# Placing the attention keys from the context's transpose, in a fused cross-attention and mixture-of-experts kernel

## The chip, the cores and the metric

The kernel runs on one core of a Trainium2 chip. The metric is the device time of one execution in microseconds (us). Besides the timed runs there is one profiled execution, with a trace of every instruction.

## The reference

The input `x` and the context `ctx` are 16 batches of 128 tokens by 128 features. One attention layer with 16 heads of 8 features and two softmaxes is followed by a feed-forward layer with 8 experts, of which each token uses two. Cut to what matters:

```python
def xattn(q, k, v, wq1, wk1, wq2, wk2, wv, wo, gain):   # k and v are both ctx
    qh, kh, vh = (t.reshape(B, S, h, hd) for t in (q, k, v))
    q1, k1 = einsum('bshd,hed->bshe', qh, wq1), einsum('bshd,hed->bshe', kh, wk1)
    q2, k2 = einsum('bshd,hed->bshe', qh, wq2), einsum('bshd,hed->bshe', kh, wk2)
    vp = einsum('bshd,hed->bshe', vh, wv)
    s1 = einsum('bshe,bthe->bhst', q1, k1) / sqrt(hd)
    s2 = einsum('bshe,bthe->bhst', q2, k2) / sqrt(hd)
    attn = softmax(s1) - gain * softmax(s2)
    o = einsum('bhst,bthe->bshe', attn, vp)
    return normalise_each_head(o).reshape(B, S, D) @ wo.T

x = x + xattn(layernorm(x), ctx, ctx, ...)
x = x + ffn(layernorm(x), gate_w, w1s, w2s)             # top 2 of 8 experts
```

## The kernel before

The order of the work is written out by hand: every engine has its own program, with waits on semaphores (`wait_ge`), and nothing is reordered. The attention stage goes through the 16 batches in software pipelining. The weights of queries and keys are folded into one matrix, so the keys enter the scores as the context itself, and the queries as `u`, the projected input.

**Keys.** Scores are matmuls in the type float32r, and exactness comes from splitting a number into a rounded high part and a low remainder. The stationary layout `k_p[u]` (three buffers, `LIVE`) holds for a batch, for each of four groups `g` of heads and each of four heads `q` in a group, a block of 32 partitions: 8 rows high part, 8 rows low part, 8 rows high part again, one row of ones, 7 rows of zeros. The rows outside a head's own block are zero, so that one matmul gives four heads side by side. It is made in these steps. `split_keys(b)` on POOL writes `ctx_b` (a copy of the batch, for the value projection) and `ctx_x` (high, low, high, ones, zeros along the free dimension). `turn_keys(b)` on TensorE transposes `ctx_x` in four pieces into PSUM (`p_k`). `keep_keys(b)` on ScalarE copies them to `k_t`. `place_keys(b)` on SP's queue issues four DMAs of 64 KB, one per `q`, from `k_t` into `k_p`.

**Context and values.** `turn_x(b)` on TensorE transposes the normalised input `xn` and `ctx_b`; `keep_xt(b)` on ScalarE copies both transposes to `xt`; `project(b)` multiplies the first half with the folded query weights and the second half with the value weights `v_w`. `split_q` on VectorE and `copy_q` on POOL make `u_x`, and `turn_q` transposes it.

**Scores.** `score_max(b, u, k)` for k = 0 to 7 computes scores with queries as the stationary operand, and VectorE finds their row maxima (`find_max`). `turn_max`, `keep_max` and the DMA of `place_max` put the maxima into a row of `u_t`, and `score_mix` computes the transposed scores, already less the maximum, for the exponential on ScalarE (`exp`). `mix` multiplies the exponentials with the values.

**The step.** Step i does the maxima of batch i + 1, the exponentials of batch i, the end of batch i - 1 and i - 2, and prepares batch i + 2. On TensorE a step begins with two `score_max` of batch i + 1, then `turn_x(i + 2)`, the last two `mix` of batch i - 1, `project(i + 2)`, and `score_mix` of batch i alternating with the other `score_max`. `turn_keys(i + 2)` follows `project_out(i - 2)`, or the fourth `score_max` in the six steps that also route tokens. On SP the order of a step is

```python
for i in range(B - 1):
    if i < B - 2:
        place_keys(i + 2)
    place_max(i + 1, (i + 1) % LIVE)
    if i < E:
        empty_region(i)     # three DMAs of zeros
        ...                 # and the load of w2 of expert i
```

After the attention stage, rows scattered to the experts' slots by POOL are read back in 39 tiles, go through the experts' two matmuls, and are scattered back and added.

Of the kernel before, what the change touches and what calls it, by code (L numbers as in the profile page):

```python
# [23 lines left out]
F32 = mybir.dt.float32  # L24
F32R = mybir.dt.float32r
# [7 lines left out]
H, HD = 16, 8  # L33
# [73 lines left out]
def build(nc, x, ctx, wq1, wk1, wq2, wk2, wv, wo, gain, gate_w, w1s, w2s,  # L107
          c_weights, c_routing, c_tiles,
          slots, results, out):
    with ExitStack() as stack:  # L110
# [50 lines left out]
        ctx_x = sb("ctx_x", [128, H, R], F32R)  # L161
# [4 lines left out]
        k_t = sb("k_t", [128, G, S], F32R)  # L166
# [71 lines left out]
        keys_turned = sem("keys_turned")  # L238
        keys_kept = sem("keys_kept")
        keys_placed = sem("keys_placed")  # L240
        cleared = sem("cleared")
# [66 lines left out]
        ZEROED = 6 + LIVE + 3 + 3  # L308
        PRESET = ZEROED + 1 + LIVE
# [3 lines left out]
        def _(sp):  # L313
# [37 lines left out]

            place_keys(0)
            place_keys(1)
            sp.wait_ge(preset, 1)
# [72 lines left out]
        def _(pool):  # L427
# [3 lines left out]
            nc.gpsimd.memset(ctx_x[:, :, SPLIT:R].bitcast(F32), 0.0).then_inc(preset, 1)  # L431
# [11 lines left out]
            nc.gpsimd.memset(ctx_x[:, :, SPLIT].bitcast(F32), 1.0).then_inc(preset, 1)  # L443
# [3 lines left out]

            def split_keys(b):

                if not isinstance(b, int) or b >= 1:  # L450
                    pool.wait_ge(keys_turned, b)
                    pool.wait_ge(xt_turned, b)
                pool.wait_ge(preset, PRESET)
                k = ctx_sb[:, b, :].rearrange("p (h d) -> p h d", d=HD)
                hi = ctx_x[:, :, 0:HD]
                nc.gpsimd.tensor_copy(ctx_b[:, :], ctx_sb[:, b, :])
                nc.gpsimd.tensor_copy(hi, k).then_inc(keys_hi, 1)
                pool.wait_ge(keys_hi, b + 1)
                nc.gpsimd.tensor_tensor(ctx_x[:, :, HD:2 * HD], ctx_b[:, :].rearrange("p (h d) -> p h d", d=HD), hi.bitcast(F32), ALU.subtract)
                nc.gpsimd.tensor_tensor(ctx_x[:, :, 2 * HD:3 * HD], hi.bitcast(F32), zero[:, :].unsqueeze(2).broadcast_to([128, H, HD]), ALU.add).then_inc(keys_split, 1)  # L460
# [21 lines left out]

            split_keys(0)
            nc.gpsimd.memset(k_p[2][:, :, :, :].bitcast(F32), 0.0).then_inc(cleared, 1)
            split_keys(1)
            copy_q(0)
            split_keys(2)
# [26 lines left out]
            def step(i, m, tail=True, most=True, next_x=True):  # L514
# [11 lines left out]
                if most:  # L526
                    copy_q(i + 2)
# [3 lines left out]
                if next_x:  # L531
                    split_keys(i + 3)
                    normalise(i + 3)
# [33 lines left out]
        def _(pe):  # L567

            pe.wait_ge(wprep, 5)
# [9 lines left out]
            def turn_x(b):  # L579
                pe.wait_ge(xn_ready, b + 1)  # L580
                pe.wait_ge(keys_split, b + 1)
# [8 lines left out]
            def turn_keys(b):  # L590
                pe.wait_ge(keys_split, b + 1)
                after(pe, q_kept, 2 * b)
                for g in range(G):
                    m = nc.tensor.transpose(p_k[:, 128 * g:128 * g + 128],  # L594
                                            ctx_x[:, Q * g:Q * g + Q, :].rearrange("p h r -> p (h r)").bitcast(F32), ident[:, :])
                m.then_inc(keys_turned, 1)

            def turn_q(b, t):
# [4 lines left out]
                else:  # L603
                    pe.wait_ge(keys_kept, b + 1)
# [5 lines left out]
            def score_max(b, u, k):  # L610
# [4 lines left out]
                if k == 0:  # L615
                    pe.wait_ge(keys_placed, 16 * Q * (b + 1))
# [895 lines left out]
```

## Time and profile before

| | us |
|---|---|
| median of 3 runs | 306.78 |
| lowest and highest | 305.35, 309.3 |
| profiled execution | 309.51 |
| its span, first to last instruction | 307.7 |

TensorE is busy for 84% of the span, VectorE 61%, ScalarE 55%, POOL 44%; the mean granted clock of TensorE is 0.95. The attention stage takes up the span to about 200 us, the experts the time to about 289 us, and the final sum the rest. Busy shares are means over stages with different limits, and ends of matmuls are modelled, so a stage is read from its order in time and from what each engine waits for.

### The profile page before, as it was taken

What the parts mean: (1) busy time and instruction counts of PE and PEld (TensorE: products, weight loads), DVE (VectorE), ACT (ScalarE), POOL (GpSimd) and SP (SyncE); (2) the same over time, 40 slices, a digit from 0 to 9 for tenths busy, and PEclk for the clock granted to TensorE, in tenths of its full rate; (3) what the DMA queues carried; (4) which work ended last, traced back from release to release, by engine and by line L of the source; (5) the groups of instructions that cost most, each with busy time, mean ns of one, the idle gap of its engine ahead of it and who ended that gap; (6) DMA issues with size and microseconds to landing.
All of it is one profiled execution on the core that took longest, in us unless ns stands there. A gap on an engine that the chain in (4) does not pass through costs nothing.

```text
span 307.7 us, 6900 instructions
## 1 busy us (share of the span) xinstructions
PE 257.8 (84%) x2020; PEld 206.1 (67%) x2020; DVE 189.2 (61%) x574; ACT 169.4 (55%) x398; POOL 134.0 (44%) x248
## 2 busy tenths in 40 slices
PE   0777999998999899999999967859999999999500
PEld 0554766776668577767766744439999999999400
DVE  5827767886786898878988779546731211111135
ACT  2332666876786687777768655743333333333324
POOL 7630303323331432565563454702577775444500
PEclk9995799999999999999999999969999999999955
DMA  7622154565355536122111110624676886664085
GB/s 173 167 55 72 21 171 127 156 217 184 95 160 183 159 93 202 27 53 48 50 25 38 44 39 28 178 55 139 177 203 156 256 225 196 193 195 124 3 238 171
DMA packets 43094, 39.23 MB, mean 127 GB/s; under 512 B 5413, under 2 KB 34859, under 8 KB 43058
## 3 DMA queue, kind: packets, MB, share of 16 engines
q1 hardware_dynamic: 40210, 34.35, 40.1%
q0 software_dynamic: 2272, 4.22, 3.9%
q10 hardware_dynamic: 576, 0.22, 0.4%
q8 instruction: 18, 0.29, 0.4%
q14 instruction: 18, 0.15, 0.2%
HBM read 19.60 MB, written 15.16 MB: 113 GB/s over the span
## 4 chain that ended last, share of the span: by engine, by line
PE 58%; DMA 11%; DVE 10%; SPq 4%; issue 4%; ACT 4%; POOL 2%; POOLq 0%; DVEq 0%
PE p_mix L814 13%; PE p_max L618 7%; DVE nmax L1073 6%; PE p_v L642 6%; DMA k_p<-k_t 6%; PE p_b L825 6%; PE p_v L825 6%; SPq L342 4%; PE p_mix L631 4%; PE p_x L587 3%; PE p_b L660 2%; PE p_k L594 2%; POOL slots L512 2%; DMA ctx_sb<-results 2%; PE p_max L797 2%
## 5 line engine op out<-in xcount | busy, mean ns | idle before, releaser
L1073 DVE TENSOR_REDUCE nmax<-p_max 128x4 f32<-128x512 f32 x128 | 85.3, 682 | 8.7 <-PE p_max L618 7.4
L908 ACT ACTIVATE prob<-p_mix 128x512 f32<-128x512 f32 x128 | 73.4, 595 | 19.2 <-PE p_mix L631 17.8
L631 PE MATMUL p_mix<-u_t,k_p 128*128 128x256 f32 x256 | 56.3, 312 | 3.1 <-DMA u_t<-nmax_t 2.7
L618 PE MATMUL p_max<-k_p,u_t 128*128 128x512 f32 x128 | 54.4, 449 | 3.8 <-DMA k_p<-k_t 2.2
L631 PEld LDWEIGHTS p_mix<-u_t,k_p 128*128 128x128 f32 x256 | 42.0, 192 | 13.6 <-ACT prob L908 7.9
L997 ACT ACTIVATE hid_t<-p_mix 128x512 f32<-128x512 f32 x39 | 23.3, 597 | 49.3 <-PE p_mix L814 49.2
L557 POOL DMA_INDIRECT results<-ys,dest x39 | 38.3, 983 | 26.9 <-DVE dest L1414 18.7
L814 PE MATMUL p_mix<-xs_t,w 128*128 128x128 f32 x312 | 44.8, 288 | 0.1
L814 PEld LDWEIGHTS p_mix<-xs_t,w 128*128 128x128 f32 x312 | 38.6, 195 | 2.4 <-issue 0.5
L512 POOL DMA_INDIRECT slots<-rows_x,slot x32 | 31.9, 998 | 9.9 <-issue 7.3
L642 PE MATMUL p_v<-prob,v_pad 128*32 128x256 f32 x512 | 34.5, 385 | 0.0
L618 PEld LDWEIGHTS p_max<-k_p,u_t 128*128 128x128 f32 x128 | 23.6, 195 | 8.2 <-ACT u_t L903 3.4
L467 POOL TENSOR_TENSOR u_x<-u_x,zero 128x256 fp32r<-128x256 f32 x16 | 9.8, 611 | 38.7 <-DVE u_x L1058 38.7
L473 POOL TENSOR_TENSOR od<-o 128x112 f32<-128x112 f32 x14 | 5.9, 421 | 46.8 <-DVE o L1090 46.8
L1421 DVE COPY ys<-p_b 128x128 f32<-128x128 f32 x19 | 5.6, 292 | 26.8 <-PE p_b L825 26.5
L642 PEld LDWEIGHTS p_v<-prob,v_pad 128*32 128x32 f32 x512 | 13.2, 109 | 12.1 <-issue 6.0
L825 PE MATMUL p_v<-w_all,hid_t 128*128 x160 | 21.2, 276 | 0.0
L825 PE MATMUL p_b<-w_all,hid_t 128*128 x152 | 20.2, 276 | 0.0
L1421 DVE COPY ys<-p_v 128x128 f32<-128x128 f32 x20 | 5.8, 291 | 23.4 <-PE p_v L825 23.4
L825 PEld LDWEIGHTS p_v<-w_all,hid_t 128*128 128x128 f32 x160 | 19.4, 192 | 0.1
L825 PEld LDWEIGHTS p_b<-w_all,hid_t 128*128 128x128 f32 x152 | 18.5, 192 | 0.1
L1058 DVE CAST u_x<-p_x 128x256 fp32r<-128x256 f32 x16 | 6.8, 425 | 17.8 <-PE p_x L588 17.8
(190 smaller groups left out, 428.6 us busy)
## 6 DMA issues: line engine op xcount, KB each, us to landing
w<-in_L_ffn_w1s_dram SPq DMA_DIRECT2D x39, 256.0 KB
slots<-zeros SPq DMA_DIRECT2D x17, 451.5 KB, 3.3
k_p<-k_t SPq DMA_DIRECT2D x64, 64.0 KB, 2.1
xs<-slots SPq DMA_DIRECT2D x39, 64.5 KB
w_all<-in_L_ffn_w2s_dram SPq DMA_DIRECT2D x8, 256.0 KB, 3.9
slots<-zeros SPq DMA_DIRECT2D x8, 193.5 KB, 3.6
x_sb<-results SPq DMA_DIRECT2D x4, 256.0 KB, 4.6
ctx_sb<-results SPq DMA_DIRECT2D x4, 256.0 KB, 5.2
```

The source lines that it names most:

```text
L342: sp.dma_start(k_p[u][R * q:R * q + R, :, q, :].bitcast(F32), k_t[R * q:R * q + R, :, :].bitcast(F32)).then_inc(keys_placed, 16)
L512: nc.gpsimd.indirect_dma_start(slots, bass.IndirectOffsetOnAxis(slot[:, c, b:b + 1], 0), rows_x[:, c, b, :], None).then_inc(done, 16)
L557: nc.gpsimd.indirect_dma_start(results, bass.IndirectOffsetOnAxis(dest[u][:, :], 0), ys[u][:, :], None, bounds_check=last_result, oob_is_e ...
L618: nc.tensor.matmul(p_max[k % 2][:, :], u_t[u][:, g, t, :], k_p[u][:, g, :, :].rearrange("p q s -> p (q s)"), start=True, stop=True).then_i ...
L631: m = nc.tensor.matmul(p_mix[h % 2][:, 256 * k:256 * k + 256], k_p[u][:, h // 2, HALF * (h % 2) + k, :], u_t[u][:, h // 2, :, :].rearrange ...
L642: m = nc.tensor.matmul(p_v[R * q:R * q + R, 0:256], v_pad[u][:, q, R * g:R * g + R], prob[:, g, q, :], start=(g == 0), stop=(g == G - 1))
L814: m = nc.tensor.matmul(p_mix[u][:, T * c:T * c + T], w1[w][:, 128 * c:128 * c + 128], xs_t[u][:, :], start=True, stop=True)
L825: m = nc.tensor.matmul(p_y[:, 0:D], hid_t[u][:, c, :], w2_all[:, bass.ds(e, 1), c, :].rearrange("p e d -> p (e d)"), start=(c == 0), stop= ...
L908: nc.scalar.activation(prob[:, h // 2, HALF * (h % 2):HALF * (h % 2) + HALF, :].rearrange("p k n -> p (k n)"), p_mix[h % 2][:, :], ACT.Exp ...
L997: nc.scalar.activation(hid_t[u][:, :, :].rearrange("p c s -> p (c s)"), p_mix[u][:, :], ACT.Silu).then_inc(silu_done, 1)
L1073: nc.vector.tensor_reduce(nmax[:, :, k % G, k // G], p_max[k % 2][:, :].rearrange("p (n s) -> p n s", s=S), AX.X, ALU.max, negate=True).th ...
L1421: nc.vector.tensor_copy(ys[u][:, :], (p_v, p_b)[j % 2][:, 0:D]).then_inc(ys_kept, 1)
```

## The change

The keys no longer have a transpose of their own. `turn_keys` and `keep_keys` are gone, with `ctx_x` and `k_t`. `order_keys(b)` on POOL writes `ctx_b` with the features in another order (q, d, g instead of g, q, d), and the value weights get the same order of rows (four multiplications on VectorE instead of one). The second half of `xt` is then the transposed context with the 32 features of each `q` on 32 neighbouring partitions. `split_keys(b)` on POOL waits for `xt`, rounds it to `k_hi`, and writes the remainder to `k_lo`; each has one buffer, so it also waits until the batch before is placed. `place_keys(b)` issues twelve DMAs of 16 KB: four of `k_hi` to the first rows, four of `k_hi` to the third, four of `k_lo` to the second. The ones are placed once per buffer, by four DMAs each (`place_ones`), ahead of the first two batches. `order_keys(i + 3)` takes the place of `split_keys(i + 3)` on POOL, and `split_keys(i + 2)` stands directly ahead of `copy_q(i + 2)`.

```diff
+            def place_piece(b, n, piece):
+
+                for q in range(Q):
+                    first = R * q + HD * n
+                    sp.dma_start(k_p[b % LIVE][first:first + HD, :, q, :].bitcast(F32), piece[R * q:R * q + R, :].bitcast(F32)).then_inc(keys_placed, 16)
+
+            def place_ones(u):
+
+                for q in range(Q):
+                    first = R * q + SPLIT
+                    sp.dma_start(k_p[u][first:first + 1, :, q, :].bitcast(F32), ones[0:G, :]).then_inc(ones_placed, 16)
+
             def place_keys(b):
 
-                u = b % LIVE
-                sp.wait_ge(keys_kept, b + 1)
+                after(sp, mix_scored, 8 * (b - LIVE) + 8)
                 sp.wait_ge(cleared, LIVE)
-                after(sp, mix_scored, 8 * (b - LIVE) + 8)
-                for q in range(Q):
-                    sp.dma_start(k_p[u][R * q:R * q + R, :, q, :].bitcast(F32), k_t[R * q:R * q + R, :, :].bitcast(F32)).then_inc(keys_placed, 16)
+                sp.wait_ge(keys_hi, b + 1)
+                place_piece(b, 0, k_hi)
+                place_piece(b, 2, k_hi)
+                sp.wait_ge(keys_split, b + 1)
+                place_piece(b, 1, k_lo)
...
+            sp.wait_ge(preset, PRESET)
+            sp.wait_ge(cleared, LIVE)
+            place_ones(0)
             place_keys(0)
+            for u in range(1, LIVE):
+                place_ones(u)
             place_keys(1)
-            sp.wait_ge(preset, 1)
...
+            def order_keys(b):
+
+                if b >= 1:
+                    pool.wait_ge(xt_turned, b)
+                nc.gpsimd.tensor_copy(ctx_b[:, :].rearrange("p (q d g) -> p g q d", q=Q, d=HD),
+                                      ctx_sb[:, b, :].rearrange("p (g q d) -> p g q d", q=Q, d=HD)).then_inc(keys_ready, 1)
+
             def split_keys(b):
...
+                pool.wait_ge(xt_kept, b + 1)
+                after(pool, keys_placed, 16 * 3 * Q * b)
+                k = xt[:, 128:256]
+                nc.gpsimd.tensor_copy(k_hi[:, :], k).then_inc(keys_hi, 1)
                 pool.wait_ge(keys_hi, b + 1)
...
+                nc.gpsimd.tensor_tensor(k_lo[:, :], k, k_hi[:, :].bitcast(F32), ALU.subtract).then_inc(keys_split, 1)
...
+            order_keys(0)
+            nc.gpsimd.memset(k_p[2][:, :, :, :].bitcast(F32), 0.0).then_inc(cleared, 1)
+            order_keys(1)
             split_keys(0)
...
+            copy_q(0)
+            order_keys(2)
             split_keys(1)
...
                 if most:
+                    split_keys(i + 2)
                     copy_q(i + 2)
...
                 if next_x:
-                    split_keys(i + 3)
+                    order_keys(i + 3)
                     normalise(i + 3)
...
-                    pe.wait_ge(keys_placed, 16 * Q * (b + 1))
+                    pe.wait_ge(keys_placed, 16 * 3 * Q * (b + 1))
+                    if b == 0:
+                        pe.wait_ge(ones_placed, 16 * Q * LIVE)
...
+                after(act, keys_split, b)
                 nc.scalar.activation(xt[:, :], p_x[:, 0:256], ACT.Copy).then_inc(xt_kept, 1)
...
-            for n in range(5):
+            for n in range(4):
                 nc.vector.tensor_tensor(wide_w[:, n, :, :], small_w[:, n, :].unsqueeze(1).broadcast_to([128, H, HD]),
                                         heads[:, :].unsqueeze(2).broadcast_to([128, H, HD]), ALU.mult).then_inc(wprep, 1)
+            for g in range(G):
+                nc.vector.tensor_tensor(wide_w[:, 4, :, :].rearrange("p h d -> p (h d)").rearrange("p (q d g) -> p g q d", q=Q, d=HD)[:, g, :, :],
+                                        small_w[:, 4, :].unsqueeze(1).broadcast_to([128, Q, HD]),
+                                        heads[:, Q * g:Q * g + Q].unsqueeze(2).broadcast_to([128, Q, HD]), ALU.mult).then_inc(wprep, 1)
```

## Rows read from the trace of the kernel before

**Rows 1.** Page, the chain that ended last, by line:

```profile
PE p_mix L814 13%; PE p_max L618 7%; DVE nmax L1073 6%; PE p_v L642 6%; DMA k_p<-k_t 6%; PE p_b L825 6%; PE p_v L825 6%; SPq L342 4%; PE p_mix L631 4%; PE p_x L587 3%; PE p_b L660 2%; PE p_k L594 2%; POOL slots L512 2%; DMA ctx_sb<-results 
```

**Rows 2.** The chain in order of time: start, us, what:

```profile
67.61 3.69 DMA k_p<-k_t
71.39 0.71 PE p_max L618 x2
```

**Rows 3.** Who waited for whom: us in total, times, longest:

```profile
PE p_max L618 <- DMA k_p<-k_t: 2.2, 4, 0.6
```

**Rows 4.** Timeline of TensorE, the first matmuls of steps 0, 1 and 14:

```profile
29.72 1.19 PE L618 MATMUL p_max<-k_p,u_t 128*128 128x512 f32 x2
...
41.01 0.70 PE L618 MATMUL p_max<-k_p,u_t 128*128 128x512 f32 x2
...
178.76 0.70 PE L618 MATMUL p_max<-k_p,u_t 128*128 128x512 f32 x2
```

**Rows 5.** Timeline of all engines in step 11:

```profile
146.04 0.70 PE L618 MATMUL p_max<-k_p,u_t 128*128 128x512 f32 x2
146.22 0.28 DVE L1079 CAST nmax_t<-p_x 32x128 fp32r<-32x128 f32 x1 [0.20 <-PE p_x L623]
...
147.54 0.39 POOL L480 TENSOR_TENSOR on<-od,orstd 128x112 f32<-128x112 f32 x1
...
149.43 0.62 POOL L467 TENSOR_TENSOR u_x<-u_x,zero 128x256 fp32r<-128x256 f32 x1
...
149.89 0.60 PE L594 MATMUL p_k<-weights_c,ctx_x 128*128 128x128 f32 x4
...
151.15 2.53 SPq L342 DMA_DIRECT2D k_p<-k_t  x4
...
156.17 0.69 PE L618 MATMUL p_max<-k_p,u_t 128*128 128x512 f32 x2
```

**Rows 6.** Timeline of all engines in step 6, which had waited:

```profile
92.05 0.71 PE L618 MATMUL p_max<-k_p,u_t 128*128 128x512 f32 x2 [0.41 <-DMA k_p<-k_t]
...
93.02 0.38 ACT L893 ACTIVATE xt<-p_x 128x256 f32<-128x256 f32 x1 [0.29 <-PE p_x L583]
```

**Rows 7.** Groups of instructions by line: busy us, mean ns:

```profile
L457 POOL CAST ctx_x<-ctx_sb 128x128 fp32r<-128x128 f32 x16 | 4.7, 292 | 0.0
```

**Rows 8.** Instructions on tile k_p: duration in ns, min/median/max:

```profile
L342 SPq DMA_DIRECT2D k_p<-k_t x64: 586/602/1631, 13.9 to 176.0; - x64
...
DMA to landing us min/median/max: 2.0/2.1/3.7
```

**Rows 9.** Instructions on tile nmax_t, the same columns:

```profile
L332 SPq DMA_DIRECT2D u_t<-nmax_t x16: 575/584/642, 30.3 to 190.1; - x16
```

**Rows 10.** Timeline of SP's queue:

```profile
13.91 8.92 SPq L342 DMA_DIRECT2D k_p<-k_t  x8
...
41.88 1.59 SPq L350 DMA_DIRECT2D slots<-zeros  x3
43.51 1.14 SPq L363 DMA_DIRECT2D w_all<-in_L_ffn_w2s_dram  x1
...
207.53 0.33 SPq L379 DMA_DIRECT2D w<-in_L_ffn_w1s_dram  x1
```

**Rows 11.** Timeline of all engines at the beginning:

```profile
12.44 0.38 ACT L893 ACTIVATE xt<-p_x 128x256 f32<-128x256 f32 x1 [0.78 <-PE p_x L583]
...
22.52 0.71 PE L618 MATMUL p_max<-k_p,u_t 128*128 128x512 f32 x2
...
31.37 0.38 ACT L893 ACTIVATE xt<-p_x 128x256 f32<-128x256 f32 x1 [3.27 <-PE p_x L583]
```

**Rows 12.** Stretches of time: busy us by engine, TensorE's granted clock, DMA:

```profile
201.60:201.80 0.20, 0.00 (x0) 0.00 (x0) 0.20 (x2) 0.05 (x1) 0.00 (x0) 0.52 0.00 0
...
288.50:289.00 0.50, 0.14 (x2) 0.00 (x0) 0.32 (x2) 0.37 (x2) 0.30 (x1) 1.00 0.17 33
293.50:294.00 0.50, 0.00 (x0) 0.00 (x0) 0.00 (x0) 0.00 (x0) 0.00 (x0) 0.77 0.57 170
```

More of the change, by code:

```diff
@@ L160, in build @@
         ctx_b = sb("ctx_b", [128, D])
-        ctx_x = sb("ctx_x", [128, H, R], F32R)
+        k_hi = sb("k_hi", [128, S], F32R)
+        k_lo = sb("k_lo", [128, S], F32R)
         xt = sb("xt", [128, 2 * 128])
@@ L165, in build @@
         k_p = [sb(f"k_p{u}", [128, G, Q, S], F32R) for u in range(LIVE)]
-        k_t = sb("k_t", [128, G, S], F32R)
         u_t = [sb(f"u_t{u}", [128, G, NT, S], F32R) for u in range(LIVE)]
@@ L237, in build @@
         xn_ready = sem("xn_ready")
-        keys_turned = sem("keys_turned")
-        keys_kept = sem("keys_kept")
         keys_placed = sem("keys_placed")
+        ones_placed = sem("ones_placed")
+        keys_ready = sem("keys_ready")
         cleared = sem("cleared")
@@ L307, in build @@
         NWEIGHT = 8
-        ZEROED = 6 + LIVE + 3 + 3
-        PRESET = ZEROED + 1 + LIVE
+        ZEROED = 5 + LIVE + 3 + 3
+        PRESET = ZEROED + LIVE
         block = stack.enter_context(nc.Block())
@@ L442, in _ @@
             pool.wait_ge(preset, ZEROED)
-            nc.gpsimd.memset(ctx_x[:, :, SPLIT].bitcast(F32), 1.0).then_inc(preset, 1)
             for u in range(LIVE):
@@ L481, in head_scale @@
                                         ALU.mult).then_inc(normed, 1)
+            order_keys(0)
+            nc.gpsimd.memset(k_p[2][:, :, :, :].bitcast(F32), 0.0).then_inc(cleared, 1)
+            order_keys(1)
             split_keys(0)
-            nc.gpsimd.memset(k_p[2][:, :, :, :].bitcast(F32), 0.0).then_inc(cleared, 1)
+            copy_q(0)
+            order_keys(2)
             split_keys(1)
-            copy_q(0)
-            split_keys(2)
             copy_q(1)
@@ L567, in _ @@
         def _(pe):
-            pe.wait_ge(wprep, 5)
+            pe.wait_ge(wprep, 4 + G)
             pe.wait_ge(w_loaded, 16 * NWEIGHT)
@@ L580, in turn_x @@
                 pe.wait_ge(xn_ready, b + 1)
-                pe.wait_ge(keys_split, b + 1)
+                pe.wait_ge(keys_ready, b + 1)
                 nc.tensor.transpose(p_x[:, 0:128], xn[:, :], ident[:, :])
@@ L588, in project @@
                 nc.tensor.matmul(p_x[:, 256:384], xt[:, 128:256], v_w[:, :], start=True, stop=True).then_inc(projected, 1)
[L590 to L596, printed above, removed]
             def turn_q(b, t):
@@ L603, in turn_q @@
                 else:
-                    pe.wait_ge(keys_kept, b + 1)
+                    after(pe, q_kept, 2 * b)
                 for g in range(G):
@@ L667, in _ @@
                 turn_x(b)
-                turn_keys(b)
                 project(b)
@@ L753, in step @@
                     rank(RANKED_AT[i])
-                if most and i not in GATED_AT and i not in RANKED_AT:
-                    turn_keys(i + 2)
                 maxima(2)
@@ L763, in step @@
                         pe.wait_ge(route_read, 2 * RANKED_AT[i] + 2)
-                    turn_keys(i + 2)
                 if tail:
@@ L892, in keep_xt @@
                 after(act, projected, b)
+                after(act, keys_split, b)
                 nc.scalar.activation(xt[:, :], p_x[:, 0:256], ACT.Copy).then_inc(xt_kept, 1)
-            def keep_keys(b):
-                act.wait_ge(keys_turned, b + 1)
-                after(act, keys_placed, 16 * Q * b)
-                nc.scalar.activation(k_t[:, :, :].rearrange("p g s -> p (g s)"), p_k[:, :], ACT.Copy).then_inc(keys_kept, 1)
             def keep_q(b, u, t):
@@ L929, in _ @@
                 keep_xt(b)
-                keep_keys(b)
                 keep_q(b, b, 0)
@@ L959, in step @@
                     first_scales(7, 3, EARLY, B)
-                if most and i not in GATED_AT and i not in RANKED_AT:
-                    keep_keys(i + 2)
                 exp(i, 2)
-                if most and (i in GATED_AT or i in RANKED_AT):
-                    keep_keys(i + 2)
                 exp(i, 3)
```

11 lines of the change are left out of this document (removed).

## The prediction

> **What bounds the kernel now.** I read the chain that ended last first [rows 1]: matmuls of the attention stage (L618, L642, L631), the row maxima of VectorE (L1073) and already the transfers k_p<-k_t with their issues (L342) stand on it. The attention stage repeats one step per batch. Its mark is the first score_max of a step (L618, k = 0, batch i + 1 in step i), which I call the start of step i: 29.72 us for step 0, 41.01 for step 1, 178.76 for step 14 [rows 4]. Steps 1 to 13 thus take 137.75 us, 10.6 each. Then I followed one of them in order of time [rows 5]: its start is at 146.04, the next at 156.17, with TensorE and VectorE dense in between. The four key DMAs are issued from 5.11 us after the start, for 2.53 us, and land just ahead of the next start. The margin is small: in four steps score_max did wait for k_p, 2.2 us together [rows 3], with the last landing directly ahead of the matmul [rows 2]. So the question is how late twelve DMAs land instead of four.
>
> **Price of an issue.** The 64 KB DMA k_p<-k_t holds SP's queue for a median of 602 ns, with an outlier of 1631, and lands 2.1 us later [rows 8]; four in a row take 2.53 us [rows 5], a pitch of (2.53 - 0.60) / 3 = 0.643. The new ones are 16 KB, 32 pieces of 512 B, from SBUF to SBUF with rearranged partitions. The trace has one of just that size and kind, u_t<-nmax_t, at 584 ns [rows 9]. A quarter of the bytes saves 18 ns, so I take 0.60 with the pitch of 0.643. The ends are 0.33, the shortest issue in the trace (w1, a plain load [rows 10]), and 0.69, a guess for a tenth of outliers. Twelve take 11 x 0.643 + 0.60 = 7.7 us.
>
> **The steady step.** Keys now come from xt, so everything from the start of a step to the next start is one row of waits: score_max, turn_x, keep_xt, split_keys, twelve issues, the last landing. If the keys are late, ScalarE and POOL are drained at the start, so the piece up to xt is read from a step that had waited for its keys: start 92.05, copy of xt 93.02 to 93.40 [rows 6], 1.35 after the start. split_keys(i + 2) stands ahead of copy_q on POOL. With 0.1 to begin and the rounding at the price of the cast of L457, 0.29 [rows 7], the first issue comes at 1.75. The remainder k_lo follows while SP issues the eight high pieces and is hidden; copy_q, which before began 3.39 after the start [rows 5], isn't delayed by the two. SP ends at 1.75 + 7.7 = 9.45, landing and the matmul's start behind it are 2.1 + 0.1 [rows 2, 8]. The next step starts at 11.6: a loop of its own, 1.0 longer than a step now.
>
> **The queues passed.** On SP, place_max(i + 1), in steps 0 to 7 also three zero DMAs and a load of w2, stand behind place_keys(i + 2). The maxima are kept 0.46 after the next start now [rows 5], so 10.6 into the step, and some half microsecond earlier without the transposes. Then place_max to 10.8, zeros 1.59, w2 1.14 [rows 10]: SP is free at about 13.5, and the next keys_hi is at 11.6 + 1.75 = 13.35. So SP itself is a hair late there. On POOL, the tail of the step before (head_scale, copy_rows, in steps 9 to 14 a scatter) stands ahead of split_keys; it began 1.50 after the start [rows 5], but hangs on the kept maxima, which now come some 1.5 us ahead of the start, so only a scatter can still be in the way, by a few tenths. POOL's new wait for the landing of batch i + 1 is the same event as the start and is over by then. ScalarE's new wait (keys_split of the batch before) is long past. place_max lands at 10.8 + 2.1 = 12.9, 1.3 into the next step, ahead of its score_mix, which stands behind project. For SP, POOL and issue outliers together I add 0.3 per step, between 0 and 0.8: 11.9.
>
> **What is removed earns nothing in this loop.** Four transposes (0.60 us [rows 5]), the copy k_t and some of POOL's work leave engines that now wait at the end of the step. Were the keys not late, the transposes would be worth at most 0.6 per step.
>
> **The preamble.** Before, SP issues the first eight key DMAs from 13.91 [rows 10], and score_max of batch 0 starts at 22.52 [rows 11]. After: xt of batch 0 is copied at 12.82 [rows 11]; 0.3 for the rounding and an allowance of 0.4 for three more multiplications of weights make 13.5. The four ones of buffer 0 I count as issued by then (2.6 more if not). Then SP issues twelve keys, eight ones, twelve keys. The first score_max also waits for all ones: 13.5 + 20 x 0.643 + 2.2 = 28.6. Step 0 waits for the second twelve: 13.5 + 32 x 0.643 + 2.2 = 36.3; the eight maxima in between need 29.72 - 22.52 = 7.2 and are done at 35.8. That is +6.6. In step 0, at half clock, xt is kept 31.75 - 29.72 = 2.03 after the start [rows 4, 11]; 2.03 + 0.4 + 7.7 + 2.2 = 12.3 against 11.3: +1.0.
>
> **TensorE's clock.** Its idle time grows from next to nothing to some 2 us at the end of each step. The granted clock fell to 0.5 about half a microsecond after a thin stretch of matmuls had ended (row of 201.6), but only 5 us after a dense one had (matmuls end in the row of 288.5, the fall is in that of 293.5) [rows 12]. These stalls follow dense work. At half clock xt would be 0.7 later (2.03 against 1.35), and the rest of the step could outlast the transfers; I bound it by 0 to 1.2 per step and take 0.2.
>
> **The sum**, on the profiled execution (309.5 us, span 307.7): preamble 6.6, step 0 1.0, thirteen steps 13 x 11.9 - 137.75 = 16.9, clock 13 x 0.2 = 2.6. Together 27, so 336.6. What follows step 14 is unchanged. The median of the runs shown is 306.8, 2.7 lower, and on it the forecast is **334 us**. About 2% is what a measurement here can tell from no change.
>
> **Rivals.**
> *The issue is cheap* (the other side). The next start comes at about 4 + 12 x p. The keys are hidden when that is under 10.6 - 0.6, so from a pitch p of 0.50 downwards: then up to 0.6 of transposes in 14 steps and the 2.2 of waits go, and the preamble costs 13.5 + 32 x 0.5 + 2.2 - 29.7 = 2 at p = 0.5 and nothing at 0.33: 296 to 298 at best. At 0.55 the step is that of now. For it speaks w1's 0.33 [rows 10], against it the 0.58 of the same kind of DMA [rows 9]. The Trainium skill, page "DMA: Bandwidth & Descriptors", section "Issuing engines are not separate DMA queues", says that the time to initiate a DMA is usually small relative to the DMA itself; by that rule this rival would hold. The trace disagrees for this shape: 0.60 of issue beside 2.1 to landing.
> *The clock falls in every stall.* 1.2 per step, 13 x 1.2 = 16 in place of 2.6: 347; with the upper end for SP too (0.8 per step in place of 0.3) 354. For it the fall at 201.6, against it that at 293.5. The Trainium skill, page "TensorE: Matmul & The Clock Gate", section "HAM oscillation — how this bites in real kernels", describes a loop whose DMA wait throttles TensorE again on every pass; by that rule this rival would hold, and no row here shows such a loop.
> *A milder price.* At u_t's 0.584 without any gap and without the 0.3, the step is 1.75 + 7.0 + 2.2 = 11.0, the preamble 4.7: 306.8 + 4.7 + 0.3 + 5 = 317.
>
> **Chances.** The forecast's case (323 to 341) 0.52, slower still (342 to 358) 0.16, the milder price (313 to 322) 0.12, no change 0.10, faster 0.10. The range 311 to 352 leaves out the cheap issues and the far end of the clock. Slower by over 2% is 0.80, within 2% 0.10, faster 0.10.
>
> **What would show it.** Right: some 200 issues of about 0.6 us on SP for k_p, back to back in twelves; starts of steps about 12 us apart; score_max waiting 1 to 2 us for the DMA of k_p in nearly every step; step 0 near 36. Wrong: issues under 0.5, steps under 10.5, or TensorE dense to the end of each step. The largest risk is the price of an issue: 0.1 on it moves the time by 14 x 1.2 + 3 = 20 us, and at 0.1 less the change is already no loss.

## The result and the profile after

The changed kernel takes **343.56 us** (median of 4 runs, 341.44 to 345.16), the kernel before, run beside it, 308.04 us (4 runs, 305.35 to 310.2). The ratio is **1.118, interval 1.105 to 1.131**: slower. A ratio is formed from the means of the runs and leaves out a run over 1.5% above the fastest of its kernel, so it can differ a little from the ratio of the medians. The forecast was 334 us, in a range of 311 to 352; the time lies inside the range, but in the case "slower still" (342 to 358), which had a chance of 0.16, and not in the forecast's own case (323 to 341). The profiled execution took 341.44 us with a span of 339.6, which is 31.9 us longer than the profiled execution before; the sum had said 27.

Page after, the chain that ended last, by engine and by line. It answers to [rows 1]: SP's queue had 4% of that chain on its key DMAs (L342), now its key DMAs (L339) have 28%, and with the landing of k_lo a third of the run hangs on them.

```profile
PE 35%; SPq 34%; DMA 14%; DVE 6%; issue 5%; POOL 3%; ACT 2%; POOLq 0%; DVEq 0%
SPq L339 28%; PE p_mix L824 11%; DMA k_p<-k_lo 7%; PE p_b L835 5%; PE p_v L835 4%; PE p_max L632 4%; PE p_v L656 3%; DVE nmax L1078 2%; POOL slots L531 2%; DMA slots<-rows_x,slot 2%; DMA ctx_sb<-results 2%; PE p_mix L645 1%; DMA xs<-slots 1%; SPq L345 1%; SPq L363 1%
```

Instructions on tile k_p after, duration in ns, min/median/max. They answer to [rows 8, 9]: the 64 KB copy had 586/602/1631.

```profile
L339 SPq DMA_DIRECT2D k_p<-k_hi x128: 652/666/994, 14.3 to 206.1; - x128
...
L339 SPq DMA_DIRECT2D k_p<-k_lo x64: 652/666/941, 20.0 to 208.9; - x64
L345 SPq DMA_DIRECT2D k_p<-ones x12: 572/573/722, 10.0 to 27.2; - x12
```

Who waited for whom after: us in total, times, longest. [rows 3] had 2.2 us in four waits; now every start but the last of the steps 0 to 14 has one, 24.1 us in 14.

```profile
PE p_max L632 <- DMA k_p<-k_lo: 24.1, 14, 3.5
...
PE p_max L632 <- DMA k_p<-ones: 2.2, 1, 2.2
```

Timeline of TensorE after, the first matmuls of batch 0 and of steps 0, 1, 8, 9 and 14. They answer to [rows 4, 11]: step 0 at 29.72, step 1 at 41.01, step 14 at 178.76. The bracket is the idle time before the matmul and what ended it. Two matmuls of 1.19 us in place of 0.70 mean that the step began at half clock: the granted clock is 0.50 from 62.80 to 63.80, where step 2 begins so, and 1.00 from 87.90 to 89.00, where step 4 begins with 0.70.

```profile
28.98 1.19 PE L632 MATMUL p_max<-k_p,u_t 128*128 128x512 f32 x2 [2.17 <-DMA k_p<-ones]
...
37.78 1.19 PE L632 MATMUL p_max<-k_p,u_t 128*128 128x512 f32 x2 [1.08 <-DMA k_p<-k_lo]
...
50.06 0.70 PE L632 MATMUL p_max<-k_p,u_t 128*128 128x512 f32 x2 [1.56 <-DMA k_p<-k_lo]
...
137.78 1.19 PE L632 MATMUL p_max<-k_p,u_t 128*128 128x512 f32 x2 [2.38 <-DMA k_p<-k_lo]
...
150.52 0.71 PE L632 MATMUL p_max<-k_p,u_t 128*128 128x512 f32 x2 [1.13 <-DMA k_p<-k_lo]
...
211.82 0.70 PE L632 MATMUL p_max<-k_p,u_t 128*128 128x512 f32 x2
```

Steps 1 to 13 last 211.82 - 50.06 = 161.76 us, 12.44 each, where they were 10.6. The chain of one of them, step 9, in order of time (start, us, what; ten of the twelve issues are left out):

```profile
150.52 0.71 PE p_max L632 x2
...
151.48 0.39 ACT xt L904
...
151.93 0.30 POOL k_hi L475
...
152.31 0.69 SPq L339
...
159.42 0.67 SPq L339
...
160.13 2.06 DMA k_p<-k_lo
...
162.27 0.70 PE p_max L632 x2
```

This is the row of waits of the forecast, in its order. Counted from the start, xt is kept after 1.34 us, the rounding lasts 0.30, the first issue comes at 1.79; eleven issues at a pitch of 7.82 / 11 = 0.711 follow, the last lands 2.06 after it **began**, and the next step starts 0.08 later, 11.75 in all.

Over steps 1 to 13 (from the timelines of SP and TensorE, step by step) the parts are, in us:

| part of a step | forecast | step 9 | mean of 13 |
|---|---|---|---|
| start to first issue | 1.75 | 1.79 | 2.37 |
| first issue's begin to last issue's end | 7.7 | 8.48 | 8.58 |
| end of last issue to next start | 2.2 | 1.48 | 1.49 |
| SP, POOL, outliers, clock | 0.5 | | (in the parts) |
| step | 12.1 | 11.75 | 12.44 |

The preamble: step 0 starts at 37.78 (forecast 36.3) and lasts 12.28 (12.3), from other parts than forecast: the issues take 8.41 in place of 7.7, and from their end to the next start it is 1.40 in place of 2.2. What follows step 14 takes 339.6 - 211.82 = 127.8 (128.9 before). Against the sum these are +1.5, 0, 13 x 0.34 = +4.4 and -1.1, together +4.8, from 27 to 31.9.

### The profile page after: what moved, and what is told of

Same layout as the page of the kernel before. It is cut to its first block, busy times and chain, and to the rows that moved or that the text cites. A ratio compares the mean times of both kernels' runs of the same rounds, so it can differ in the third digit from the quotient of the medians.

```text
span 339.6 us, 6851 instructions
## 1 busy us (share of the span) xinstructions
PE 259.5 (76%) x1956; PEld 202.0 (59%) x1956; DVE 187.1 (55%) x577; ACT 163.0 (48%) x382; POOL 130.0 (38%) x230
## 4 chain that ended last, share of the span: by engine, by line
PE 35%; SPq 34%; DMA 14%; DVE 6%; issue 5%; POOL 3%; ACT 2%; POOLq 0%; DVEq 0%
SPq L339 28%; PE p_mix L824 11%; DMA k_p<-k_lo 7%; PE p_b L835 5%; PE p_v L835 4%; PE p_max L632 4%; PE p_v L656 3%; DVE nmax L1078 2%; POOL slots L531 2%; DMA slots<-rows_x,slot 2%; DMA ctx_sb<-results 2%; PE p_mix L645 1%; DMA xs<-slots 1%; SPq L345 1%; SPq L363 1%
## 5 line engine op out<-in xcount | busy, mean ns | idle before, releaser
L632 PE MATMUL p_max<-k_p,u_t 128*128 128x512 f32 x128 | 56.9, 472 | 29.1 <-DMA k_p<-k_lo 24.1
L645 PEld LDWEIGHTS p_mix<-u_t,k_p 128*128 128x128 f32 x256 | 41.2, 191 | 14.4 <-ACT prob L914 8.9
L632 PEld LDWEIGHTS p_max<-k_p,u_t 128*128 128x128 f32 x128 | 24.6, 204 | 36.3 <-issue 32.7
L656 PE MATMUL p_v<-prob,v_pad 128*32 128x256 f32 x512 | 37.4, 412 | 0.0
L475 POOL CAST k_hi<-xt 128x128 fp32r<-128x128 f32 x16 | 4.7, 294 | 45.9 <-ACT xt L904 40.8
L656 PEld LDWEIGHTS p_v<-prob,v_pad 128*32 128x32 f32 x512 | 14.0, 115 | 13.9 <-issue 8.5
L904 ACT ACTIVATE xt<-p_x 128x256 f32<-128x256 f32 x16 | 6.1, 384 | 30.1 <-PE p_x L603 30.1
```

Source lines behind the costliest of these rows:

```text
L632: nc.tensor.matmul(p_max[k % 2][:, :], u_t[u][:, g, t, :], k_p[u][:, g, :, :].rearrange("p q s -> p (q s)"), start=True, stop=True).then_i ...
L645: m = nc.tensor.matmul(p_mix[h % 2][:, 256 * k:256 * k + 256], k_p[u][:, h // 2, HALF * (h % 2) + k, :], u_t[u][:, h // 2, :, :].rearrange ...
L656: m = nc.tensor.matmul(p_v[R * q:R * q + R, 0:256], v_pad[u][:, q, R * g:R * g + R], prob[:, g, q, :], start=(g == 0), stop=(g == G - 1))
```

## The experiments

Each ratio goes by runs of the kernel before on the same chip (medians 306.8 to 308.9 us). Starts and steps are those of the profiled execution. Two changed kernels may have run on different chips, on which the kernel before differs by up to 2 us.

| kernel | us | ratio to before, interval | step 0 at | mean of steps 1 to 13 |
|---|---|---|---|---|
| before | 308.04 | 1 | 29.72 | 10.60 |
| after | 343.56 | 1.118, 1.105 to 1.131 | 37.78 | 12.44 |
| e1, eight copies | 314.21 | 1.029, 1.023 to 1.035 | 33.27 | 10.85 |
| e2, sixteen copies, same bytes | 386.05 | 1.261, 1.254 to 1.268 | 42.99 | 15.08 |
| e3, before with twelve copies | 413.66 | 1.351, 1.346 to 1.357 | 34.13 | 17.84 |
| e4, late ones | 344.25 | 1.111, 1.100 to 1.122 | 35.32 | see text |
| e5, k_lo from ScalarE's queue | 325.77 | 1.058, 1.048 to 1.068 | 37.85 | 11.16 |
| e6, TensorE kept busy | 339.32 | 1.102, 1.092 to 1.113 | 37.54 | 12.40 |
| e7, eight copies, zeros first | 312.71 | 1.017, 1.007 to 1.026 | 33.22 | 10.70 |
| e8, five copies through device memory | 331.20 | 1.076, 1.059 to 1.093 | 32.62 | 12.14 |
| e9, e4 + e5 + e7's order | 324.61 | 1.056, 1.049 to 1.064 | 35.12 | 11.09 |
| e10, before without the transposes | 303.11 | 0.985, 0.981 to 0.990 | 27.64 | 10.26 |
| e11, e4 + e6 | 337.38 | 1.097, 1.092 to 1.102 | 35.00 | 12.31 |
| e12, five copies, one batch ahead | 306.13 | 0.996, 0.993 to 0.999 | 30.68 | 10.36 |

My theory: the loss is SP's time for issuing, one issue after another, within the row of waits from a step's start to the next. Rivals: bytes or transfers in flight; the clock that falls in the stalls; POOL and the new order.

### The number of issues, up and down (e1, e2)

e1 leaves out the second copy of k_hi, so the scores lack one of three products:

```diff
                 place_piece(b, 0, k_hi)
-                place_piece(b, 2, k_hi)
```

> The changed kernel without the second placement of the high part: eight key DMAs per batch instead of twelve (the product of the query's remainder with the keys is left out of the scores). If SP's issues set the step: first issue 1.8 us after the start, 8 x 0.71 of issues, 1.5 of landing = 9.0, less than the engines need, so steps of about 10 us, step 0 starting near 33.6 and a time of about 304 us (298 to 309). If it is the later source of the keys (xt) or TensorE's clock, and not the number of issues: steps stay above 11.5 and the time above 330.

e2 moves the same bytes in sixteen DMAs:

```diff
-                place_piece(b, 1, k_lo)
+                for s in (0, S // 2):
+                    for q in range(Q):
+                        first = R * q + HD
+                        sp.dma_start(k_p[b % LIVE][first:first + HD, :, q, s:s + S // 2].bitcast(F32), k_lo[R * q:R * q + R, s:s + S // 2].bitcast(F32)).then_inc(keys_placed, 16)
```

> The changed kernel with the low part placed by eight DMAs of 8 KB instead of four of 16 KB: sixteen issues per batch, the same bytes. If SP's issues set the step: 4 x 0.71 = 2.8 us more in each of 14 steps and 5.7 in the preamble, about 389 us. If the bytes that the DMA engines move set it: no change, 344.

Instructions on tile k_p in e2, ns min/median/max; L339 has copies of 16 KB, L358 of 8 KB:

```profile
L339 SPq DMA_DIRECT2D k_p<-k_hi x128: 652/666/720, 14.0 to 246.9; - x128
L358 SPq DMA_DIRECT2D k_p<-k_lo x128: 652/666/1256, 19.7 to 252.5; - x128
```

Half the bytes cost the same 666 ns. Sixty-four more issues (four in each of 16 batches) made 386.05 - 343.56 = 42.5 us, **0.66 us per issue**, with the bytes unchanged: number, not bytes. The steps say the same: 15.08 - 12.44 = 2.64 us for four issues. e1 took 64 away and gained 29.4 us, 0.46 each: above the forecast's 304, as the steps then run into something else. The timeline of SP in e1 around the start at 66.78 shows what:

```profile
67.26 0.56 SPq L332 DMA_DIRECT2D u_t<-nmax_t  x1
67.86 1.60 SPq L362 DMA_DIRECT2D slots<-zeros  x3
69.51 1.11 SPq L379 DMA_DIRECT2D w_all<-in_L_ffn_w2s_dram  x1
70.75 2.83 SPq L339 DMA_DIRECT2D k_p<-k_hi  x4
```

SP issues the copy of the maxima (67.26), then the zeros and w2 of the step, and gets to the next keys 3.97 us after the start. In seven of the steps 1 to 8 this is 3.1 to 4.0 us. In steps 10 and 11, which have no zeros, it is 3.5, and there a scatter stands ahead of the rounding on POOL.

### SP's order (e7)

e1 with the zeros and w2 ahead of the maxima:

```diff
-                place_max(i + 1, (i + 1) % LIVE)
                 if i < E:
                     empty_region(i)
...
+                place_max(i + 1, (i + 1) % LIVE)
```

> The eight copies of e1 (the second piece of k_hi is left out, so the scores lack one of three products), and SP issues the zeros and the w2 load of a step ahead of the copy of the maxima instead of behind it. In e1 SP reaches the next keys in steps 1 to 7 only 3.4 us after the start, behind the maxima and these four issues (2.7 us). If that order set those steps, the first issue falls back to 1.8 us after the start and 0.9 to 1 us per step is gained in 7 or 8 steps: 306 to 308. If something else set them (landing, VectorE's maxima), it stays at 312 to 315.

The starts wait for no keys any more but one (0.27 us), as this theory said, but the steps only fell from 10.85 to 10.70 and the time to 312.71: the number was the rival's. The wait moved. Who waited for whom in e7, the first score_mix of a step for the copy of its maxima, on the weight load (PEld) and on the matmul (PE):

```profile
PEld p_mix L644 <- DMA u_t<-nmax_t: 8.2, 7, 1.9
...
PE p_mix L644 <- DMA u_t<-nmax_t: 6.3, 7, 1.4
```

These are the same seven waits seen on two rows, so they are not added: 6.3 us on the matmul, against 2.3 in two waits in e1 and 2.4 in two in the changed kernel. Put behind the zeros, the maxima leave later.

### Who issues (e5, e9)

From batch 2 on SP issues the eight copies of k_hi alone, and ScalarE the four of k_lo (`place_lo`), between its exponentials:

```diff
+                if most:
+                    after(act, mix_scored, 8 * (i + 2 - LIVE) + 8)
+                    place_lo(i + 2, 0, 2)
                 exp(i, 2)
+                if most:
+                    place_lo(i + 2, 2, Q)
```

> The same twelve copies of 16 KB per batch, but from batch 2 on ScalarE's queue issues the four of k_lo, two after the second exponential of a step and two after the third; SP issues the eight of k_hi. If SP's issue time is the bound (0.65 to 0.7 us each, one after another), four fewer on SP make a step as long as with eight copies (10.85 us instead of 12.44), the preamble keeps its twelve: 13 x 1.6 = 21 us less, 322 us, and up to 13 us more of that is lost if ScalarE's four issues of some 0.65 us stand in the way of its exponentials (322 to 335). If it is the number of copies or their bytes in flight, whoever issues them, it stays at 340 to 345.

325.77: the same twelve copies, 18 us less, so it is the queue that issues them. Instructions on k_p in e5, ns min/median/max:

```profile
L339 SPq DMA_DIRECT2D k_p<-k_hi x128: 652/667/852, 14.4 to 192.8; - x128
...
L939 ACTq DMA_DIRECT2D k_p<-k_lo x56: 681/682/1325, 43.4 to 192.0; - x56
```

ScalarE pays too, 682 ns. Its timeline in step 0, where an exponential waits 1.88 us behind two issues that take 2.04:

```profile
43.36 2.04 ACTq L939 DMA_DIRECT2D k_p<-k_lo  x2
45.45 0.60 ACT L915 ACTIVATE prob<-p_mix 128x512 f32<-128x512 f32 x1 [1.88 <-issue]
45.47 1.40 ACTq L939 DMA_DIRECT2D k_p<-k_lo  x2
```

That step takes 14.38 us, the later ones 11.16. The Trainium skill, page "DMA: Bandwidth & Descriptors", section "Issuing engines are not separate DMA queues", says that starting DMAs on several engines saves only the sequencer's time for initiating them, usually small against the DMA. The first half agrees with e5, where moving four of twelve issues gave 18 us. The second half does not hold here: an issue is 0.67 us beside 2.06 from its begin to the landing, twelve stand in a row, and that time was the loss.

e9 puts e4, e5 and e7's order together.

> The three edits of e4, e5 and e7's order together, with the whole computation: k_lo on ScalarE's queue in the loop, zeros and w2 ahead of the copy of the maxima, the third buffer's ones late. If the terms are SP's queue and add up: 325.8 less 2 us for the ones and less some 0.4 us in each of seven steps for the order, 319 to 323 us, steps of 10.8 to 11.1 us of which 10.7 is what the engines need (e7), so not below the kernel before. If POOL's and ScalarE's work were the bound, no change against e5: 325 to 327.

It took 324.61, between the two ranges. The ones gave 2.7 us at step 0 (37.85 to 35.12), the order nothing that shows (steps 11.09 against 11.16), and step 0 lasted 14.79. No start of steps 1 to 13 waits for keys any more, and the steps are still 0.4 longer than e7's; that this is ScalarE's issues ahead of its exponentials is argued from the rows above and not shown, as no kernel took them away alone.

### The twelve issues alone (e3)

The kernel before, with its k_t in pieces of 8, 8 and 16 rows, twelve DMAs, and nothing else of the change:

```diff
-                for q in range(Q):
-                    sp.dma_start(k_p[u][R * q:R * q + R, :, q, :].bitcast(F32), k_t[R * q:R * q + R, :, :].bitcast(F32)).then_inc(keys_placed, 16)
+                for lo, hi in ((0, HD), (HD, 2 * HD), (2 * HD, R)):
+                    for q in range(Q):
+                        sp.dma_start(k_p[u][R * q + lo:R * q + hi, :, q, :].bitcast(F32), k_t[R * q + lo:R * q + hi, :, :].bitcast(F32)).then_inc(keys_placed, 16)
```

> The kernel before, with its own transposes and copy, but its keys placed by twelve DMAs (8, 8 and 16 rows of each block) instead of four, the same bytes. If the number of issues is what costs: the first issue comes 5.1 us after the start of a step, then 12 x 0.66 to 0.71 and 1.5 to 2.1 of landing, steps of about 15 us, 376 us. If what costs is that the keys come from xt: 308 to 312.

It took 413.66, some 38 us above that. The starts of steps 1 and 2 in TensorE's timeline, and SP's twelve issues between them:

```profile
50.24 1.19 PE L619 MATMUL p_max<-k_p,u_t 128*128 128x512 f32 x2 [4.91 <-DMA k_p<-k_t]
...
67.28 1.19 PE L619 MATMUL p_max<-k_p,u_t 128*128 128x512 f32 x2 [4.94 <-DMA k_p<-k_t]
```

```profile
57.38 8.43 SPq L343 DMA_DIRECT2D k_p<-k_t  x12
```

The issues take 8.43 us as in the changed kernel. But every step begins at half clock (1.19 us), after stalls of 4.7 to 5.7 us from step 1 on, and the first issue comes 57.38 - 50.24 = 7.14 after the start, where [rows 5] had 5.11. The granted clock is 0.50 from 50.20 to 54.00, on the way to that issue. Here the rival of the clock holds, with stalls of 5 us; how many of the 38 us are the clock's is not shown, as e3 was not run with TensorE kept busy. It is the loop that the Trainium skill describes, page "TensorE: Matmul & The Clock Gate", section "HAM oscillation — how this bites in real kernels": a wait for DMA throttles TensorE again on every pass. e3 agrees in every step, the changed kernel in four of the steps 1 to 13. e3 also says what the change does well: its first issue comes 1.8 to 3.1 us after the start, and so twelve issues cost it 35 us and not 106 (413.66 - 308.04).

### The clock (e6) and the preamble (e4, e11)

e6 runs four matmuls that nobody reads at the head of each stall:

```diff
                     turn_max(i + 1)
+                    if most:
+                        for k in range(4):
+                            nc.tensor.matmul(p_max[1][:, 0:256], ident[:, :], qk_w[:, :, :].rearrange("p t n -> p (t n)"), start=True, stop=True)
```

> Four extra matmuls (ident by the folded weights, 256 columns, result never read) behind the transpose of the maxima, so that TensorE works for about the first microsecond of each stall. If the length of the stall is SP's issue time and the clock is only a small part, the four starts at half clock (0.6 to 0.7 us each by the rows of the changed kernel) are gained at most: 339 to 344. If the clock that falls in every stall is what the step lost, 325 to 335.

339.32 (338.98 to 339.49): 4.2 us under the changed kernel, and its runs lie within 0.5 us where those of the changed kernel spread over 3.7 at a mean granted clock of 0.92 to 0.95. So the clock is some 4 us of the 35 (by the ratios 1.118 and 1.102, whose intervals just overlap), and with it goes the spread. In the profiled execution no step from 1 on begins at half clock, and the first issue comes 2.05 us after the start in the mean in place of 2.37; but the steps are 12.40, only 0.04 shorter, as 1.71 in place of 1.49 passes from the last issue to the next start. The four matmuls themselves may take that back; no run separates it.

e4 issues the ones of the third buffer behind the keys of batch 1, and the first scores of a buffer wait for its own ones alone:

```diff
-            for u in range(1, LIVE):
-                place_ones(u)
+            place_ones(1)
             place_keys(1)
+            place_ones(2)
```

> The copies of ones for the third buffer go behind the keys of batch 1 on SP instead of ahead of them, and the first scores of a buffer wait for its own ones alone. If the preamble pays SP's issue time for each copy, the first score_max comes at 24.4 to 25 instead of 28.98, and step 0 starts four issues earlier, at 35.3 instead of 37.78; step 0's maxima then wait some 0.4 us longer, so 2 us in all: 341.5 us. If the preamble is held up by POOL or by landing, step 0 stays at 37.5 to 38 and the time at 343.5.

Timeline of TensorE in e4, step 0:

```profile
35.32 1.19 PE L632 MATMUL p_max<-k_p,u_t 128*128 128x512 f32 x2 [1.50 <-DMA k_p<-k_lo]
```

The term is there: step 0 at 35.32 in place of 37.78. The total doesn't show it: the profiled run has a clock of 0.90 and steps of 13.0, and the interval holds the ratio of the changed kernel. So the late ones were run once more on top of e6:

> The late ones of e4 on top of the four extra matmuls of e6, whose runs lie within 0.5 us of each other. If the ones are a term of the preamble that e4's total hid behind the clock of its runs: 2 to 2.5 us under e6, 337 us, step 0 near 35.3. If the gain of the preamble is given back later: 339 to 340.

337.38 against 339.32: 1.9 us, near the 2 to 2.5 expected. But the two ran on different chips, the kernel before beside e11 was 1.9 us lower as well, and the intervals of the ratios overlap, so the total still does not show it. Shown is the start of step 0, 35.00 against 37.54; step 0 itself, 13.89 against 12.36, gives 1.5 of these 2.5 us back.

### What the removed work was worth (e10)

The kernel before without its key transposes and ScalarE's copy from batch 2 on, so the keys stay those of batch 1; SP issues its four copies at the start of each step:

```diff
-                if most and i not in GATED_AT and i not in RANKED_AT:
-                    turn_keys(i + 2)
...
-                if most and i not in GATED_AT and i not in RANKED_AT:
-                    keep_keys(i + 2)
```

> The kernel before without the key transposes and without ScalarE's copy from batch 2 on; SP issues its four copies of 64 KB at the start of each step, of keys that stay those of batch 1, so they land well ahead of the next start. What is left is a step without the removed work and without any wait for keys. If that work is on no path of the step, as e7's 10.7 us says, only the 2.2 us of waits go: 304 to 308 us, steps of 10.4 to 10.6. If the four transposes are worth their whole 0.6 us in each step: 296 to 300, steps of 10.0.

303.11, ratio 0.985: just under the first range, 3.9 us less than its kernel before (307.04). Of these 2.2 are waits for keys [rows 3]; the rest, 1.7 us over 14 steps, is what the transposes and the copy are worth: some **0.1 us per step** of their 0.60 on TensorE (0.07 to 0.25 by the interval). In the profiled run, the fastest of six, the steps average 10.26; by that it would be 0.34 less 2.2 / 13 = 0.17, so 0.1 to 0.2. The start of step 0, 27.64 against 29.72, is not part of this: TensorE's granted clock from 24 to 28 us is 0.85 in this run and 0.51 in the run before. By e10, the change could have won some 4 us with cheap issues, not 10.

### Fewer issues, and a batch ahead (e8, e12)

e8 has POOL put hi, lo and hi into one tile, writes it to device memory in one DMA and reads it back in four of 32 rows, a piece of ones among them:

```diff
+                sp.dma_start(keys_d[:, 0:3, :], k_3[:, :, :].bitcast(F32)).then_inc(keys_out, 16)
+                sp.wait_ge(keys_out, 16 * b + 32)
                 for q in range(Q):
...
+                    first = R * q
+                    sp.dma_start(k_p[b % LIVE][first:first + R, :, q, :].bitcast(F32),
+                                 keys_d[R * q:R * q + R, :, :].rearrange("p n s -> n p s")).then_inc(keys_placed, 16)
```

> All three pieces, but with five issues: POOL writes hi, lo and hi into one tile, one copy takes it to device memory, and four copies of 64 KB bring it back, 32 rows each; the rows of ones ride along as a fourth piece, so their twelve copies are gone too. If the number of issues on SP is what the change costs, the chain is 1.35 us to xt, 0.1, 0.9 on POOL, 0.65 issue, about 3 us landing, 4 x 0.65 issue and about 3 us landing: 11.3 us at most from a start to the next, some 10.6 to 11.3 per step and a preamble like that before the change: 302 to 316 us. If the cost of the change is in its bytes or in POOL's and TensorE's new order, it stays above 330.

331.20, a miss. The issues are as cheap as meant; instructions on keys_d, ns min/median/max:

```profile
L342 SPq DMA_DIRECT2D k_p<-keys_d x64: 629/630/785, 16.9 to 196.9; - x64
L338 SPq DMA_DIRECT2D keys_d<-k x16: 319/326/552, 15.0 to 192.6; - x16
```

But the chain of step 3 in order of time (start 70.09) shows two landings one after the other, beside the zeros that go to the same memory:

```profile
73.97 3.25 DMA keys_d<-k
...
77.24 0.65 SPq L342
...
79.28 3.87 DMA k_p<-keys_d
...
83.25 1.16 PE p_max L625 x2
```

3.25 and 3.87 us are 7.1 where two landings of 2.06 would be 4.1, and the write itself comes 3.9 after the start, behind the maxima, the zeros and w2 on SP (2.4 expected). In steps 9 to 13, which have no zeros and no w2, the writes on that chain land in 1.9 to 2.5 us, the reads still in 3.6 to 3.7, and the steps take 11.0 in place of the 12.9 of steps 1 to 8. Fewer issues alone don't do it as long as everything lies between a start and the next.

e12 takes the row apart: turn_x turns the context of batch b + 1 beside the rows of b, POOL splits it a step early, the write to device memory goes in the step before, double-buffered, and the four reads are issued at the start of the step whose end needs them.

```diff
+                sp.wait_ge(keys_out[b % 2], 16 * (b // 2) + 32)
...
+                if i < B - 3:
+                    keys_away(i + 3)
                 place_max(i + 1, (i + 1) % LIVE)
...
+                pool.wait_ge(xt_kept, max(b, 1))
```

> The whole computation with five copies per batch, and the keys one batch ahead: turn_x turns the context of batch b + 1 beside the rows of batch b, POOL splits it a step early, one copy takes hi, lo and hi to device memory in the step before, and the four copies of 64 KB back are issued at the start of the step whose end needs them. If the loss of the change is the row of waits from the start of a step to its keys, and issues on SP within it, nothing waits for keys any more: steps of 10.3 to 10.5 us as in e10, step 0 at 29 to 31: 302 to 307 us, the same as or up to 1.5% below the kernel before. If device memory's latency (e8) still shows, or POOL's 0.3 us more, or the removed transposes bring nothing in this form, steps stay at 10.7 or longer: 308 to 316.

**306.13, ratio 0.996 (0.993 to 0.999)**: the whole computation, and within 2% no change from the kernel before. SP's queue around the start at 102.38, four reads and the write for the step after next; then two starts:

```profile
104.69 2.66 SPq L342 DMA_DIRECT2D k_p<-keys_d  x4
...
110.62 0.97 SPq L355 DMA_DIRECT2D keys_d<-k  x1
113.00 0.58 SPq L334 DMA_DIRECT2D u_t<-nmax_t  x1
```

```profile
112.51 0.70 PE L648 MATMUL p_max<-k_p,u_t 128*128 128x512 f32 x2
...
122.87 0.70 PE L648 MATMUL p_max<-k_p,u_t 128*128 128x512 f32 x2
```

The step is 10.36, no start of a step waits for keys, and step 0 comes at 30.68. This is 37 us below the changed kernel with its idea kept, the keys from the context's transpose. It has both fewer issues and another order. That fewer issues alone do not do it is what e8 shows; which part of the new order did it was not separated.

## Why the prediction was right, and where its steps missed

- **Right: what bounds it.** The row from start to start is the one forecast, and the row of step 9 follows it link by link. e1, e2 and e5 show that it is the number of issues on one queue (0.66 us each) and neither bytes nor transfers. Shown.
- **Missed: the pitch of an issue, 0.643.** It is 0.711, an issue 0.666 against 0.60. The forecast went by the 584 of a copy of the same size and type [rows 9], which is not what this one costs. The forecast let a smaller DMA be cheaper, by 64 KB against 16; e2 shows no such dependence between 16 and 8 KB, and e3's smaller pieces of k_t cost a median of 685 where 64 KB cost 602. This is +0.9 per step and +1.5 us in the preamble. The upper end of 0.69 lies above the issue and below the pitch. The 0.068 on the pitch was worth 0.8 in step 9 and some 12 us over the kernel, so the warning that 0.1 us per issue is worth 20 us was right.
- **Missed: the landing.** The view gives the time *from issue* to landing, 2.1. The forecast added it to the end of the last issue, and so counted 0.60 twice, in each step and in the preamble. The trace of the kernel before had it: SP's four issues ahead of [rows 2] end at 65.67 + 2.54 = 68.21, and the landing there is counted from 67.61, the last issue's begin.

```profile
65.67 2.54 SPq L342 DMA_DIRECT2D k_p<-k_t  x4
```

  From the begin of the issue it is 2.06 in step 9. This is -0.7 per step. The two misses nearly cancel in steps 0 and 9 (12.28 against 12.3, 11.75 against 11.6), and that is luck: without the double count and with the pitch as forecast the sum would have given about 323, some 20 us under the result.
- **Missed in part: SP and POOL, "a hair late".** The first issue comes at 2.37 in the mean and not at 1.75. In steps 1, 3, 4, 6 and 7 SP comes to the keys 2.1 to 2.8 after the start, behind the maxima, three zeros and w2. The forecast let the copy of the maxima leave some 1.4 ahead of the start; in steps 3 and 6 it left 0.6 and 0.7 ahead. Timeline of SP around the start at 112.53:

```profile
111.80 0.55 SPq L332 DMA_DIRECT2D u_t<-nmax_t  x1
112.39 1.59 SPq L363 DMA_DIRECT2D slots<-zeros  x3
114.03 1.13 SPq L380 DMA_DIRECT2D w_all<-in_L_ffn_w2s_dram  x1
115.27 1.40 SPq L339 DMA_DIRECT2D k_p<-k_hi  x2
```

  In step 11 a scatter stands ahead of the rounding on POOL, and the first issue comes at 3.07, 1.3 late where "a few tenths" were expected. POOL in step 11, which starts at 173.94:

```profile
175.59 1.03 POOL L531 DMA_INDIRECT slots<-rows_x,slot  x1 [0.18 <-issue]
176.62 0.31 POOL L475 CAST k_hi<-xt 128x128 fp32r<-128x128 f32 x1
```

  For SP, POOL, outliers and the clock together the allowance was 0.5 per step. The first issue came 0.6 late in the mean, 8.0 us in the 13 steps: 3.4 by SP, 2.7 by the clock, 1.3 by POOL in step 11, the rest in tenths; outliers added 0.1 per step. So the size was nearly right.
- **The clock, 0.2 per step.** Steps 2, 5, 8 and 13 began at half clock and kept xt at 1.9 to 2.0 in place of 1.34; their first issues came 2.7 us late together, 0.2 per step. Right for the profiled execution. The other three runs, with a lower clock, took 0.9 to 3.7 us more; so the median lies 2.1 above the profiled execution, and the kernel before has its median 1.5 below its own, which is why the medians differ by 35.5 and the profiled executions by 31.9. The rival that the clock falls in every stall is refuted for the changed kernel's stalls of 0.3 to 3.5 us, as nine of its steps 1 to 13 began at full clock, and borne out for those of e3. The length of the stall alone did not decide it: step 13 began at half clock after 1.66 us, step 12 at full clock after 2.72. Step 0 begins at half clock in the kernel before too, with no wait ahead of it [rows 4].
- **The preamble.** The first score_max came at 28.98 (28.6), step 0 at 37.78 (36.3). SP's queue at the beginning, first keys, ones of the other two buffers, last keys:

```profile
14.32 5.66 SPq L339 DMA_DIRECT2D k_p<-k_hi  x8
...
22.85 4.94 SPq L345 DMA_DIRECT2D k_p<-ones  x8
...
33.59 2.77 SPq L339 DMA_DIRECT2D k_p<-k_lo  x4
```

  Up to step 0 the first issue is +0.8, the issues +1.5, the landing -0.8. That the ones stand in the way of step 0 is shown by e4 and e11.
- **"What is removed earns nothing in this loop"** was right, and "at most 0.6 per step" is 0.1 to 0.2 (e10). The rival of cheap issues was refuted (the shortest key issue is 652 ns), and its 296 to 298 looks too low as well: e10 and e12 stand at 303 and 306.

Open: why an issue costs what it does. The prices do not go by bytes (0.33 us in e8 and 0.41 in e12 for 192 KB from 128 rows, 0.57 for 2 KB, 0.67 for 8 and 16 KB, 0.63 for 64 KB back), and no kernel here varied the shape alone.

## What to carry to other kernels

Count DMAs as instructions of the queue that issues them: where their number triples within a row of waits, the product of number and pitch is the cost; from 8 to 64 KB their size hardly mattered here (0.60 to 0.67 us). Ask how much of a row from start to start can be taken out of it by working a step ahead, before asking which link can be made shorter. And read from where a view counts: a time "to landing" that begins with the issue must not be added to the issue's end.

## What the runs showed of the hardware

- The queue's price of a DMA from 16 KB down to 8 KB is the same, 652/666 ns, and ScalarE's queue pays 682 for the same copy. A 192 KB copy of 128 rows to device memory pays a median of 326 (e8) or 412 (e12).
- The landing of a small copy within the chip's own memory took 1.98 to 2.15 us from its issue's begin, on the changed kernel's chain; to device memory and back, in a step with zeros and w2, 3.25 and 3.87 (e8).
- After the stalls of e3, 4.7 to 5.7 us from step 1 on, TensorE's next two matmuls took 1.19 us in place of 0.70 in every step. After those of 0.3 to 3.5 us in the changed kernel they took 1.07 to 1.19 in four of the steps 1 to 13, and not after the longest stalls alone.
